# A recurrent two-tower scorer: path-tower products 128 features wide instead of twice 64

## The edit

`path_layer` on TensorE no longer calls `product`, which makes two matmuls over 64 output features each. It issues one matmul over all 128 output features, and the semaphore is raised by that one. All other products stay as they are.

```diff
                 if n >= PATH_BANKS:
                     pe.wait_ge(s_path_read, n - PATH_BANKS + 1)
-                product(ps_path[n % PATH_BANKS][:, 0:steps * ROWS], path_weight[layer], src).then_inc(s_path_mm, 1)
+                pe.matmul(ps_path[n % PATH_BANKS][:, 0:steps * ROWS], weight[path_weight[layer]], src, start=True,
+                          stop=True, skip_group_check=True).then_inc(s_path_mm, 1)
```

## What the kernel has to compute

```python
def _tower(x, w_in, b_in, blocks):            # two blocks, HID = 128
    h = _leaky(x @ w_in + b_in)               # leaky: NEG = 0.2
    for w1, b1, w2, b2 in blocks:
        h = _leaky(_leaky(h @ w1 + b1) @ w2 + b2 + h)
    return h

def step(prev_delta, xk):
    fk, k = xk
    d = jnp.where(k == 0, fk[:, DELTA_IDX], jax.lax.stop_gradient(prev_delta))
    fk = fk.at[:, DELTA_IDX].set(d)
    fe = _tower(fk[:, :N_FLAT], fw_in, fb_in, flat_blocks)
    pe = _tower(fk[:, N_FLAT:], pw_in, pb_in, path_blocks)
    h = _leaky(jnp.concatenate([fe, pe], axis=-1) @ cw1 + cb1)
    delta = jax.nn.sigmoid(h @ cw2 + cb2)[:, 0]
    return (delta, delta)
```

## Baseline

| | before |
|---|---|
| time, median of 3 runs | 558.93 us (558.27 to 559.66) |
| the profiled execution | 560.02 us |
| its span, slowest core | 558.2 us |
| TensorE matmul busy | 489.8 us, 88% of the span |
| TensorE weight load busy | 358.3 us, 64% |
| VectorE busy | 326.8 us, 59% |
| ScalarE busy | 199.5 us, 36% |
| matmul and weight-load instructions | 9241 each |
| share of ps_path in the chain that ended last | 13% |

### Its profile

The page is one execution under the profiler, slowest core; times in us unless marked ns, Lnnn a source line. Parts: engine busy times, 40 slices in busy tenths (PEclk is TensorE's granted clock), DMA queues, the critical chain, the costliest instruction groups (busy, mean ns, idle before and its releaser), DMA issues.

```text
span 558.2 us, 21437 instructions; the slowest of 8 cores (553.9 to 558.2 us)
## 1 busy us (share of the span) xinstructions
PE 489.8 (88%) x9241; PEld 358.3 (64%) x9241; DVE 326.8 (59%) x1172; ACT 199.5 (36%) x903; POOL 6.7 (1%) x5
## 2 busy tenths in 40 slices
PE   6888888888888888888888888888888888888887
PEld 3666666666666666666666666666666666666665
DVE  5766556556555555655655665665665665565541
ACT  2233333333333333333333333333333333333333
POOL 4000000000000000000000000000000000000000
PEclk9899999999999999999999999999999999999999
DMA  5000000000000000000000000000000000000000
GB/s 101 3 3 2 3 1 2 3 3 2 4 2 2 4 2 2 2 2 2 4 3 2 3 2 3 3 1 2 2 3 4 2 3 2 2 2 2 3 3 1
DMA packets 1377, 2.80 MB, mean 5 GB/s; under 512 B 562, under 2 KB 1106, under 8 KB 1268
## 3 DMA queue, kind: packets, MB, share of 16 engines
q1 hardware_dynamic: 948, 1.36, 1.2%
q10 hardware_dynamic: 336, 0.08, 0.1%
HBM read 1.40 MB, written 0.03 MB: 3 GB/s over the span
## 4 chain that ended last, share of the span: by engine, by line
PE 59%; DVE 17%; ACT 16%; issue 6%; DMA 1%; ACTq 0%; DVEq 0%
PE ps_path L343 13%; PE ps_1b L343 11%; PE ps_head L343 11%; PE ps_1a_2b L343 10%; PE ps_out L343 8%; DVE f_in L281 7%; PE ps_2a L343 6%; ACT l_2a L200 5%; ACT sigma L225 5%; ACT l_head L200 5%; DVE most_in L277 5%; DVE rest_in L278 5%; DMA first_delta<-delta 1%; PE ps_path L371 0%; DVE minus_ring L264 0%
## 5 line engine op out<-in xcount | busy, mean ns | idle before, releaser
L253 DVE TENSOR_SCALAR p_sum<-ps_path,columns_sb 128x128 f32<-128x128 f32 x128 | 44.8, 350 | 57.9 <-PE ps_path L343 57.9
L277 DVE TENSOR_TENSOR most_in<-sigma,minus_ring 128x64 f32<-128x64 f32 x128 | 28.8, 225 | 64.6 <-ACT sigma L225 64.6
L343 PE MATMUL ps_out<-l_head,sized_w 128*64 128x64 f32 x512 | 43.1, 247 | 26.3 <-ACT l_head L200 26.3
L343 PE MATMUL ps_1a_2b<-sigma,sized_w 128*64 128x64 f32 x512 | 42.9, 246 | 13.2 <-ACT sigma L225 0.3
L343 PEld LDWEIGHTS ps_out<-l_head,sized_w 128*64 128x64 f32 x512 | 25.4, 135 | 44.1 <-ACT l_head L200 43.9
L343 PEld LDWEIGHTS ps_1a_2b<-sigma,sized_w 128*64 128x64 f32 x512 | 25.4, 134 | 43.3 <-ACT sigma L225 43.2
L343 PE MATMUL ps_1a_2b<-l_2a,hidden_w 128*64 128x64 f32 x512 | 43.0, 246 | 11.4
L343 PE MATMUL ps_path<-p_mid,hidden_w 128*64 128x128 f32 x512 | 51.6, 278 | 1.2 <-issue 0.6
L200 ACT ACTIVATE l_1a<-ps_1a_2b 128x64 f32<-128x64 f32 x128 | 28.8, 225 | 66.3 <-PE ps_1a_2b L343 66.3
L250 DVE SCALAR_TENSOR_TENSOR p_sum<-ps_path,columns_sb,p_res 128x128 f32<-128x128 f32 x64 | 22.4, 350 | 47.3 <-PE ps_path L343 47.3
L343 PE MATMUL ps_1b<-f_in,hidden_w 128*64 128x64 f32 x512 | 43.0, 246 | 8.1
(11 more groups left out here) (87 smaller groups left out, 1041.2 us busy)
## 6 DMA issues: line engine op xcount, KB each, us to landing
x_all<-x SPq DMA_DIRECT2D x1, 390.0 KB
hidden_w<-hidden SPq DMA_DIRECT2D x3, 128.0 KB, 6.6
hidden_w<-hidden SPq DMA_DIRECT2D x1, 256.0 KB, 7.4
hidden_w<-hidden SPq DMA_DIRECT2D x1, 192.0 KB, 6.6
x_all<-x SPq DMA_DIRECT2D x1, 64.0 KB, 2.0
out<-delta SPq DMA_DIRECT2D x3, 8.0 KB
in_w<-inputs ACTq DMA_DIRECT2D x1, 32.0 KB, 2.2
first_delta<-delta ACTq DMA_DIRECT2D x1, 32.0 KB, 6.8
```

The lines of the kernel that those rows point to most:

```text
L253: biased = dve.tensor_scalar(total, products, column[path_bias[layer]], None, ALU.add)
L277: dve.tensor_tensor(most_in[:, :], slot(k), ring(minus_ring, k), ALU.max).then_inc(s_most_in, 1)
L343: last = pe.matmul(dst[at:at + TILE, :], w[:, at:at + TILE], src, start=start, stop=True, skip_group_check=True)
```

## Measured

Run time went up by 11.5%.

The changed kernel takes 622.72 us (median of 4 runs, 621.42 to 627.16) against 558.94 us before (4 runs, 558.27 to 559.66). The ratio is 1.1155, with a 95% interval of 1.1095 to 1.1215: 63.8 us slower. The profiled execution took 621.59 us.

The account below looks back on a forecast made before the run. It took one dependent chain of about 4.2 us per step, TensorE product, ScalarE activation, next product, as the bound. Slot delays of 0.31 to 0.41 us, taken as 0.28, times about 124 steps gave 35 us: 594 us, range 575 to 610.

Parts of the forecast that it names:

- Two halves cost no more streaming than one whole: Path products on TensorE: two 64-feature products side by side stream as fast as one over 128; halving their number saves next to nothing.
- The slots: Path-product places before ps_head's closing product, before ps_2a and behind ps_out: together 0.31 to 0.41 us a step without overlap.
- third slot: The path product's place behind ps_out: claimed to have room, so no time was added for it.
- The keep-busy matmul of the last steps of before: A 128-wide product in the tail's same slots: starts 0.10 us later, already puts 0.05 us on the chain before the head.
- unhidden weight load: At each wide path product: a full weight load that nothing hides, estimated at 0.05 to 0.10 us without a row.
- The rival of the prediction: Tail delay comes from bf16 among f32, not width; wide path products fit, time stays 557 to 559 us; within 0.3%: 5%.

## Review

### Why the prediction was right in its direction and wrong in its size

**The main cause.** A matmul over 128 output features in a stream of matmuls over 64 makes TensorE lose time on the way in and on the way out. It starts 0.11 us later than a 64-wide one in its place, and the next 64-wide one starts 0.13 us later behind it. A bf16 matmul of only 64 columns, put ahead of the untouched path products, showed it alone: 597.48 us with it 128 features wide, 561.4 us with it 64 wide, beside 560.66 us before (one run each of the two); between the same two neighbours the trace has 0.62 against 0.38 us. In the changed kernel the pair of changes stands around each path product, two of the three slots have no room for it, and the step went from 4.21 to 4.62 us. The page TensorEngine Tiling (Array Packing) of the Trainium skill, section Key Properties, says that changing the tiling mode drains TensorE; by that rule, the trace agrees, with 0.24 us for the pair of changes.

**Two halves cost no more streaming than one whole: right.** In a kernel whose products are all wide, the wide path product held TensorE for 0.27 us from its start to the next one's, and the two halves held it for 0.26 before. Nothing was to be gained.

**The slots: right, with a sum at the upper end.** The prediction worked out 0.21 to 0.26 us for the slot before the last part of ps_head, 0.10 to 0.15 us for the slot before ps_2a, and nothing for the slot behind ps_out. Measured were 0.25, 0.15 and 0.02 us. With wide products in the third slot alone the kernel took 558.89 us against 559.1 (ratio 0.9998), so that one has room indeed. The keep-busy matmul of the last steps of before had been a good witness, since it is the same change of width in the same place. It gave way after 0.21 us, the wide path product after 0.42. The 0.21 us between them had been put at 0.11 for streaming and 0.05 to 0.10 for an unhidden weight load, so the sum of the two was right at its upper end; no run shows how it splits.

**The step that failed first: "I take 0.28, since part of the load may hide".** The sum read from the rows was 0.31 to 0.41 us a step, and it was cut to 0.28 on no row at all. The mean step grew by 0.40 to 0.41 us, from 4.21 or 4.22 to 4.62, so nothing of the sum hid. On the cores that kept a full clock the whole kernel took 51 us longer, where 35 had been forecast: 16 us of the miss. By itself that gives 610 us, the very edge of the predicted range.

**The step that was missing: TensorE's clock at the start.** The prediction priced every step at 2.4 GHz and put a lower clock at nothing, without a reason; this is what carried the time beyond the range. In the changed kernel the slowest core was granted 1.2 GHz from about 13 us until after 50 us, with a step of 6.70 us there, and ended at 619.7 us where cores with a full clock ended at 605.6 to 606.7. Before, the low stretch had ended within the first 20 us, and the slowest core had ended 3 to 4 us behind the others. That is some 10 us more in the profiled runs, and about 13 in the medians. With the first 16 steps left 64 wide, the kernel took 606.37 us instead of 622.72, and 5 us of that gain are the steps' own; with only the first 16 steps wide, it was 1.47% slower than before (0.64 to 2.3%), of which about 0.9% are the steps' own (560.0 us on a core with a full clock against some 555), and its slowest core had a clock of 0.50 from 20 to 30 us and 0.51 from 30 to 40.

**The rival of the prediction** was that the delay seen in the last steps came from bf16 among f32. It fell: a bf16 matmul 64 wide in the same place started 0.11 us behind its neighbour, where an f32 product starts 0.12 behind, and its one run of 561.4 us lies within the runs of before (558.21 to 561.4).

Why wide products keep the clock down stays open. It was only shown that they do, in these first steps, and on some cores: of the three cores whose clock fell in the profiled run of the changed kernel, one was back at 2.4 GHz by 20 us.

### What to carry to other kernels

Count the changes of tile width in TensorE's stream before counting matmuls: two halves side by side can be as fast as one whole, and one product of another shape costs its own time plus about a quarter of a microsecond around it. Whether that shows is a matter of the slot: see how long TensorE would have waited there, and put an odd shape where the wait is longest. Putting odd shapes next to each other should save changes too, but no run tested it. When rows give a range for a term, don't shave it without a row, and look at the granted clock of the first steps for each core, as a change of the products' shape can also lengthen a slow start.

### What was not expected of the hardware

TensorE can be busy by its records and keep the low clock. In the one run of the kernel with every product wide, two of eight cores went to 1.2 GHz between 10 and 20 us and stayed there to the end: on core 3, matmul records cover 400.00 us of the 400 from 100 to 500 us, at a clock of 0.50, and the cores ended at 1031.1 and 1032.4 us, while the other six ran the same instructions at 2.4 GHz for nearly all of their 648 to 653 us. The page TensorE: Matmul & The Clock Gate of the Trainium skill, section Part 1: The HAM clock gate, has the clock follow from how busy the array has recently been, and full speed as the state of a busy one; by its records this array was busy and kept the lower level, and the measurement decides. The ends of matmuls are modelled in the profile, though, so that time covered by records need not be time of full work. The slowest cores of the kernel before and of the changed one had an idle TensorE near 10 us, ahead of the product on p_in of the first step (1.38 and 2.04 us), and their products were slow from about 12 and 13 us on. Such a stretch doesn't foretell the fall: in the kernel before, core 7 had 1.99 us of it and kept 1.00, while core 5 had 0.47 and shows 0.83 from 10 to 20 us. What differed between the kernels is how long the clock could then stay down.

By the distance of starts, and each form in a stream of its own width, an f32 product of 64 columns costs nearly twice as much 128 wide as in two halves (0.22 against 0.12 us), while one of 128 columns costs the same in both forms (0.27 and 0.26 us).
